# Window attention: q and k spread by 12 transfers a strip, 32-column tiles for probabilities times values, TensorE's stage without a loop

**Trace summary.** How to read it: one execution, slowest core, us unless ns; L and a number is a source line. 1 busy time by engine, 2 the same in 40 slices (tenths; PEclk the granted TensorE clock), 3 DMA queues, 4 the chain that set the end, 5 groups by cost and what they waited for, 6 DMA issues and landing times. The chain is left out here.

```text
span 823.2 us, 36151 instructions
## 1 busy us (share of the span) xinstructions
PE 733.3 (89%) x13142; PEld 566.5 (69%) x13142; DVE 578.2 (70%) x1480; ACT 472.3 (57%) x1003; POOL 289.3 (35%) x366
## 2 busy tenths in 40 slices
PE   8899994578889999999999999999999997869996
PEld 6566662347768787787878878778778886735453
DVE  2487877337667787787877878778777787766663
ACT  3355552346455575656665656657655664348885
POOL 6345563433242332332333232333243231015553
PEclk9799996559899999999999999999999999959999
DMA  3345553011111111111111111111111111002222
GB/s 91 74 107 114 115 118 73 26 42 47 46 47 40 51 43 51 42 46 51 47 46 51 43 51 42 46 51 46 51 46 43 51 42 49 3 0 50 50 49 58
DMA packets 97873, 44.02 MB, mean 53 GB/s; under 512 B 72296, under 2 KB 96744, under 8 KB 97832
## 3 DMA queue, kind: packets, MB, share of 16 engines
q1 hardware_dynamic: 94632, 40.15, 19.9%
q0 software_dynamic: 3200, 3.33, 1.8%
HBM read 9.81 MB, written 8.42 MB: 22 GB/s over the span
## 5 line engine op out<-in xcount | busy, mean ns | idle before, releaser
L1057 ACT ACTIVATE probs_t<-bank 128x512 f32<-128x512 f32 x256 | 139.5, 594 | 41.6 <-PE bank L817 41.0
L902 DVE TENSOR_TENSOR below_max<-bank,nmax 128x1024 f32<-128x1024 f32 x128 | 156.7, 1224 | 8.4
L833 PEld LDWEIGHTS bank<-v,probs_t 128*64 128x64 f32 x4096 | 130.4, 138 | 27.1 <-ACT probs_t L1057 12.8
L817 PE MATMUL bank<-consts_a_sb,below_max 128*128 128x128 f32 x1024 | 143.2, 285 | 5.6 <-DVE below_max L902 5.6
L833 PE MATMUL bank<-v,probs_t 128*64 128x18 f32 x4096 | 143.0, 213 | 1.9 <-ACT probs_t L1057 1.9
L886 DVE TENSOR_REDUCE nmax<-bank 128x16 f32<-128x1024 f32 x64 | 78.0, 1219 | 94.0 <-PE bank L804 93.9
L817 PEld LDWEIGHTS bank<-consts_a_sb,below_max 128*128 128x128 f32 x1024 | 120.8, 147 | 14.8 <-issue 5.7
L687 POOL TENSOR_TENSOR qk_parts<-q,qk_parts 128x512 f16<-128x512 f32 x32 | 36.9, 1154 | 173.5 <-ACT qk_parts L1022 173.5
L683 POOL TENSOR_TENSOR tokens_lower<-tokens_c,tokens_upper 128x512 f16<-128x512 f32 x32 | 37.1, 1158 | 156.0 <-ACT tokens_upper L1010 155.9
L890 DVE TENSOR_REDUCE tile_max<-bank 128x16 f32<-128x1024 f32 x64 | 77.9, 1217 | 11.0 <-PE bank L804 10.8
L804 PEld LDWEIGHTS bank<-k_rows,q_rows 32*64 32x64 f16 x4096 | 43.7, 109 | 30.7 <-issue 28.8
(11 more groups left out here) (136 smaller groups left out, 1399.3 us busy)
## 6 DMA issues: line engine op xcount, KB each, us to landing
q_rows<-qk_parts SPq DMA_DIRECT2D x384, 32.0 KB, 1.9
k_rows<-qk_parts SPq DMA_DIRECT2D x380, 32.0 KB, 1.9
x_in<-x_rows SPq DMA_DIRECT2D x32, 128.0 KB, 2.3
x_rows<-x SPq DMA_DIRECT2D x32, 128.0 KB, 2.4
out<-y SPq DMA_DIRECT2D x96, 32.0 KB
xw<-x_rows POOLq DMA_DIRECT2D x64, 32.0 KB, 2.3
xw<-x_rows SPq DMA_DIRECT2D x64, 32.0 KB
out<-y POOLq DMA_DIRECT2D x32, 32.0 KB, 2.0
```

The source lines that it names most:

```text
L817: last = pe.transpose(ps_pt[h2][:, n * 128:(n + 1) * 128], below[:, u % 2, h2, n * 128:(n + 1) * 128], K["ident"])
L833: last = pe.matmul(ps_o[64 * a:64 * a + 64, head * NV:(head + 1) * NV], probs_t[:, u % 2, h2, tile * 128 + a * N:tile * 128 + (a + 1) * N] ...
L902: dve.tensor_tensor(below[:, u % 2, :, :].rearrange("p h (n j) -> p (h n) j", j=N), ps_pair(u), nmax[:, u, :, :].rearrange("p h n -> p (h ...
L1057: act.activation(probs_t[:, u % 2, h2, :], ps_pt[h2], ACT.Exp).then_inc(probs_ready, 1)
```

**Old kernel.**

| what | before |
|---|---|
| median of 3 runs | 816.99 us (816.97 to 824.43) |
| the profiled execution's own time | 824.82 us |
| its span | 823.2 us |
| mean granted TensorE clock | 0.928 |
| PE busy | 733.3 us (89%), 13142 instructions |
| DVE busy | 578.2 us (70%) |
| ACT busy | 472.3 us (57%) |
| POOL busy | 289.3 us (35%) |
| all instructions | 36151 |
| instruction queues | 25 packets, 0.41 MB and 16 packets, 0.13 MB |
| q_rows<-qk_parts issues | 384 of 32.0 KB, 1.9 us to landing |
| k_rows<-qk_parts issues | 380 of 32.0 KB, 1.9 us to landing |

**Reference program.**

```python
xw = windows(layer_norm(x))                       # 8x8 windows, N = 64 tokens, C = 64
q, k, v = heads(xw @ qkv_w.T + qkv_b)             # 8 heads of 8
a  = softmax(q @ k.T * SCALE + bias)              # attention of the tokens
out = a @ v
qf, kf, vf = heads(rfft_parts(xw) @ qkv_w.T + qkv_b)   # the same on their Fourier parts
outf = softmax(qf @ kf.T * SCALE) @ vf
x = shortcut + (out + irfft(outf)) @ proj_w.T + proj_b
```

**Modification.** The two f16 parts of q and of k get a tile each. The upper part of q goes to two of the four rows by one transfer a tile that reads it twice; k's tile holds upper, upper, lower and a row of zeros, and goes out whole in one transfer a tile. In `attend` the probabilities are taken 32 columns at a time instead of 64, with the same 18 columns of values. TensorE's program for the window stage has all 32 strips written out.

```diff
-        parts = sbuf("qk_parts", [128, 2, 4, 512], F16)
+        q_parts = sbuf("q_parts", [128, 2, 2, 512], F16)
+        k_parts = sbuf("k_parts", [128, 2, 4, 512], F16)
...
+        def twice(part):
+            return part.unsqueeze(1).broadcast_to([32, 2, 512])
...
-                for rows, order, upper, lower, done in (
-                        (qs, ((0, 0), (2, 0), (1, 1)), q_upper, q_lower, q_spread),
-                        (ks, ((0, 2), (1, 2), (2, 3)), k_upper, k_lower, k_spread)):
-                    wait(sp, upper, t + 1)
-                    for part_row, part in order:
-                        if part % 2 == 1:
-                            wait(sp, lower, t + 1)
-                        if part == 3 and isinstance(t, int) and t == 0:
-                            continue
-                        for tile in range(4):
-                            sp.dma_start(rows[part_row:128:4, par, tile, :], parts[32 * tile:32 * tile + 32, par, part, :]
-                                         ).then_inc(done[par], 16)
+                wait(sp, q_upper, t + 1)
+                sp.sem_inc(sp_waited, 1)
+                for tile in range(4):
+                    sp.dma_start(qs[0:128:2, par, tile, :], twice(q_parts[32 * tile:32 * tile + 32, par, 0, :])
+                                 ).then_inc(q_spread[par], 16)
+                wait(sp, q_lower, t + 1)
+                sp.sem_inc(sp_waited, 1)
+                for tile in range(4):
+                    sp.dma_start(qs[1:128:4, par, tile, :], q_parts[32 * tile:32 * tile + 32, par, 1, :]
+                                 ).then_inc(q_spread[par], 16)
+                wait(sp, k_lower, t + 1)
+                sp.sem_inc(sp_waited, 1)
+                for tile in range(4):
+                    sp.dma_start(ks[:, par, tile, :],
+                                 k_parts[32 * tile:32 * tile + 32, par, :, :].rearrange("p x n -> p (x n)")
+                                 ).then_inc(k_spread[par], 16)
...
-                        for a in range(2):
-                            last = pe.matmul(ps_o[64 * a:64 * a + 64, head * NV:(head + 1) * NV],
-                                             probs_t[:, u % 2, h2, tile * 128 + a * N:tile * 128 + (a + 1) * N],
-                                             vw[:, par, beta * 2 + a, head, :], start=True, stop=True)
+                        for c in range(4):
+                            last = pe.matmul(ps_o[32 * c:32 * c + 32, head * NV:(head + 1) * NV],
+                                             probs_t[:, u % 2, h2, tile * 128 + 32 * c:tile * 128 + 32 * c + 32],
+                                             vw[:, par, beta * 2 + c // 2, head, :], start=True, stop=True)
...
-            each_strip(pe, body)
+            for s in range(STRIPS):
+                body(s, s % 2)
...
-                act.activation(parts[:, par, 2, :], kf[:, :], ACT.Copy).then_inc(k_upper, 1)
+                act.activation(k_parts[:, par, 0:2, :], kf[:, :].unsqueeze(1).broadcast_to([128, 2, 512]), ACT.Copy
+                               ).then_inc(k_upper, 1)
```

More of the change, by code:

```diff
@@ L595, in window_attention @@
         k_spread = [sem(f"k_spread_{n}") for n in range(2)]
-        k_first_spread = sem("k_first_spread")
+        fourth_zeroed = sem("fourth_row_zeroed")
         v_made, v_ready = sem("v_made1"), sem("v_ready1")
@@ L625, in exists @@
             return not isinstance(s, int) or 0 <= s + ahead < STRIPS
-        def keys_spread(t, par):
-            return dmas_done(t, par, 2, 12) - (4 * 16 if par == 0 else 0)
+        def twice(part):
+            return part.unsqueeze(1).broadcast_to([32, 2, 512])
         def following(s, par, u):
@@ L686, in body @@
                 wait(pool, xc_lower_ready, t + 1)
-                pool.tensor_tensor(parts[:, par, 1, :], qf[:, :], parts[:, par, 0, :], ALU.subtract).then_inc(q_lower, 1)
+                pool.tensor_tensor(q_parts[:, par, 1, :], qf[:, :], q_parts[:, par, 0, :], ALU.subtract).then_inc(q_lower, 1)
                 wait(pool, k_upper, t + 1)
                 wait(pool, q_lower, t + 1)
[L690 to L695, removed]
+                pool.tensor_tensor(k_parts[:, par, 2, :], kf[:, :], k_parts[:, par, 0, :], ALU.subtract).then_inc(k_lower, 1)
+            pool.memset(k_parts[:, :, 3, :], 0.0).then_inc(fourth_zeroed, 1)
             each_strip(pool, body)
@@ L786, in scores @@
                 if u == 0:
[L787 to L790, removed]
+                    wait(pe, q_spread[par], dmas_done(t, par, 2, 8))
+                    wait(pe, k_spread[par], dmas_done(t, par, 2, 4))
                 wait(pe, below_ready, unit - 1)
@@ L1020, in query_upper @@
                 wait(act, q_ready, t + 1)
-                wait(act, q_spread[par], dmas_done(t - 2, par, 2, 12))
-                act.activation(parts[:, par, 0, :], qf[:, :], ACT.Copy).then_inc(q_upper, 1)
+                wait(act, q_spread[par], dmas_done(t - 2, par, 2, 8))
+                act.activation(q_parts[:, par, 0, :], qf[:, :], ACT.Copy).then_inc(q_upper, 1)
             def keys(t):
@@ L1030, in key_upper @@
                 wait(act, k_ready, t + 1)
-                wait(act, k_spread[par], keys_spread(t - 2, par))
-                if isinstance(t, int) and t == 2:
-                    act.wait_ge(k_first_spread, 4 * 16)
-                act.activation(parts[:, par, 2, :], kf[:, :], ACT.Copy).then_inc(k_upper, 1)
+                wait(act, k_spread[par], dmas_done(t - 2, par, 2, 4))
+                act.activation(k_parts[:, par, 0:2, :], kf[:, :].unsqueeze(1).broadcast_to([128, 2, 512]), ACT.Copy
+                               ).then_inc(k_upper, 1)
             def values(t, par):
```

**Estimate beforehand.** TensorE was taken to bound the window stage (95.15 of 100 us busy). Gains of 52 to 69 us gave 748 to 765; with a third off, about 41 us remained: 776 us, 8 in 10 between 748 and 808.

**Effect.** Change in run time: -5.5%.

| | before | changed |
|---|---|---|
| median | 818.51 us (816.97 to 824.43) | 773.91 us (771.02 to 780.5) |
| ratio to before | 1 | 0.9446, 95% interval 0.9407 to 0.9484 |
| profiled execution, its span | 824.82 us, 823.2 us | 771.02 us, 769.4 us |
| mean granted TensorE clock | 0.928 | 0.957 |
| PE busy | 733.3 us (89%) | 675.6 us (88%) |

Measured again beside other kernels, the changed kernel took 776.46 us, ratio 0.9482 (0.9396 to 0.9567). The lines of the timeline of the changed kernel that answer to the earlier trace rows: start, duration, engine, line, operation.

A forecast was written before the change was run, and what follows sets the result against it.

The forecast's parts named there:

- The step on the spreads: Window stage: twelve issues a strip instead of 24 need 7.6 us; TensorE's wait for k transfers goes, 19 us gained.
- The step on the narrow tiles: Product with the values: four half-width tiles take 0.7 to 0.85 us a batch instead of 1.11, gaining 33 to 50 us.
- the fear that each keeps its 29 ns: Product with the values: column tiles don't overlap, 128 batches cost 119 us more, 917 us in all; slower had chance 0.14.
- The correction for VectorE: Window stage: VectorE's 12.8 us would fill 88% of a 14.5 us strip; a third off the gains, about 41 us remain.
- The step on the written-out program: TensorE's window-stage program: instructions fetched once without loop reuse, mostly hidden, but may cost some microseconds.

**Why the prediction of 776 us was right in sum and wrong in two of its terms.**

**The main cause.** The transfers that spread q and k were cut from 24 to twelve in each strip (8 of the 256 rows, 32 strips in all), and this gave nearly all of the gain. Alone, in the kernel before, it brought 822.69 to 779.52 us, 43.2 us; the full change took 773.91 and, in a second measurement, 776.46 us. Narrow tiles and the written-out program together are worth 3 to 6 us on top, about the width of the measurement's intervals.

**The step on the spreads: mechanism right, size off by more than half.** The prediction put their gain at 19 us, the wait for the last k transfer summed over the strips. In a steady strip the last of the 24 transfers landed 16.4 us after SyncE's first issue, and TensorE's scores were due after 15.35 us; hence a wait of 1.2 us in every second strip. SyncE's queue was not full, though the prediction counts 15.2 of 16.6 us for it: it waited 28.7 of 400 us for ScalarE's copy of q. With 20 issues instead of 24 the last landing came after 14.0 us, and the waits vanished from the steady strips, which then ran just as with twelve. But the price of the waits was 43 us and not 19. They took 25 us over the whole stage, nearly all in 15 waits and one more at its end: 18.6 us are named as waits for k, and two of 3.9 and 2.3 us, marked issue, end 0.09 us after the last k transfer landed. The first ones, of 3 to 4 us, were longer than the 1.2 us that was multiplied. Beside eight of the first 15 the granted clock fell to its lower level, which the prediction put at nothing: eight matmuls that take 1.16 us took 2.08 us after a wait of 1.20 us, and such strips lasted 18.8 us instead of 17.2. With the waits gone the clock was 1.00 in each of the four windows of 100 us from 200 to 600 us, against 0.91 to 1.00 before. In the two profiled executions the stretch from the first strip's `values` to the last's fell from 534.8 to 497.4 us. Of these 37 us, 23 are the waits (the last, of 2.3 us, comes behind it), and the eight strips in which the clock fell make up the other 14. The rest of the 43 lies outside that stretch, and only the last wait there is accounted for. The rows read ahead held the sign of this: a clock of 0.97 with TensorE 95% busy.

**The step on the narrow tiles: their own time right, its worth at the end wrong.** A batch is one unit's product of probabilities and values, 128 batches in all. Predicted were 0.7 to 0.85 us for a batch in tiles of 32 columns, measured 0.74 to 0.84 instead of 1.11 with tiles of 64. A record of a matmul in the trace then comes every 9 to 10 ns instead of 29, and the fear that each keeps its 29 ns, for 917 us, was unfounded. The Trainium skill, "TensorEngine Tiling (Array Packing)", Key Properties, states that different tiles can load weights and multiply in parallel; the trace agrees, with 64 records in 0.74 us over four column tiles. But some 42 us less work was put down as 33 to 50 us of gain (0.41 us times 128 is 52), less a third off the whole sum for VectorE. With wide tiles put back in the changed kernel it took 781.14 us, so only 5 to 7 us came through (3 to 6 against the spreads alone). In the changed kernel TensorE's waits in 400 us were 14.4 us for VectorE's `below_max`, 9.3 us for ScalarE's copy of v and 4.5 us of idle time marked issue, in which it waits for nothing that the profile shows; with the spreads alone it had 3.9 us of the first, and none of the other two on its matmuls. These 24 us, in about 26 strips, are most of the 34 us that the tiles save there. The correction for VectorE was thus named but too small: 20 us were taken off, and 35 or more of the 42 did not come.

**The step on the written-out program: it missed what the loop would do.** The prediction reckoned with some microseconds of cost for fetching and saw no need for the change. With wide tiles writing out indeed costs next to nothing: 781.14 us against 779.52 looped. With narrow tiles and the loop the kernel takes 862.43 us: TensorE is idle for 3.7 to 4.5 us at the head of every turn, 96 packets of instructions come in 400 us instead of 6, and the granted clock, which falls behind these pauses, averages 0.92 instead of 1.00. A turn of two strips was 1,385 instructions of TensorE with wide tiles and 1,641 with narrow tiles in half of the batches, and neither was brought again; with narrow tiles throughout it was 1,897, and it was brought again in every turn. The Trainium skill, "Runtime: NRT & Kernel Launch", Instruction fetch mechanics, gives TensorE a store of 2048 instructions, filled in blocks of 256, and says that a taken branch to a target outside a window of two blocks forces a fetch before execution goes on. The trace agrees on the blocks and on the stall, not on the window, as turns of more than five and six blocks stayed; here the measured lengths decide. So the tiles needed the third part of the change merely not to lose: alone in the kernel before they made it 938.03 us.

**The second limit, and what stays open.** With VectorE's statistics left out, which are 0.72 us a strip, the changed kernel took 773.21 us, no less within the intervals. Its waits for VectorE fell by 12 us in 400 us, and idle time marked issue rose by 14, to 18.3 us. This idle time is the wait for the next block of instructions: all 28 pauses of that kernel and all 12 of the changed one end 1.2 to 1.6 us after a packet of instructions has landed, and those above 0.3 us lie whole multiples of 256 instructions apart, to within one. Why a block comes too late at some of these places and in time at most is open. So is what a slower or faster supply alone would do: kernels with narrow tiles in half of the batches were meant to show it, had 0.6 us of such idle time at 81 packets against 4.5 at 94, and lost part of their gain to the change of tile shape.

So 776 us came from errors that cancel: the spreads were put too small by 24 us, the tiles too large by some 30 to 40, and the third that was taken off, 20 us, more than covered the difference. That the sum came so near is luck.

**What to carry to other kernels.**

Lay a queue's chain, from the first issue to the last landing (here 16.4 us), beside the time from which its first input is ready until its data are needed (here 15.35 us). Where it is just above, a few issues less remove all of the wait, and the wait is worth more than its length where TensorE's clock falls with it. Work taken off the busiest engine is worth only the gap to the next limit, here at most a sixth of the saving, so read the next engine's share in the new, shorter turn. Before making a looped program longer, count its instructions: the narrow tiles raised a turn from 1,385 to 1,897, and keeping the loop then cost some 86 us (862.43 against 776.46).

**What the runs showed of the hardware.**

- An issue from SyncE takes about 0.63 us whether it moves 32 KB (12 in 7.59 us) or 128 KB (4 in 2.53 us); the larger one landed in 2.8 us instead of 1.9.
- f32 matmuls with 128 rows of contraction and 18 moving columns come every 9 to 10 ns on four column tiles in turn ((0.74 - 0.18) / 63, (0.84 - 0.19) / 63), every 29 ns on two. The starts of the records are 7, 7, 6 and 12 ns apart on four tiles, and 7 and 52 ns apart on two.
- A wait of TensorE of only 1.2 us had about 3.4 us at the lower clock beside it in six strips and none in seven.
- A loop turn of 1,641 instructions of TensorE was not brought again, one of 1,897 was, with 3.7 to 4.5 us of idle time at its head.
- In a written-out program of small matmuls TensorE paused at places that lie multiples of 256 instructions apart, until 1.2 to 1.6 us after a packet of instructions had landed; these packets started at least 3.2 us apart.
- Changing the tile shape inside a unit made it 1.02 us where the mean of the two pure ones is 0.93, with a pause of 0.11 us at the change.
